# Update gate, update and stores of a graph layer in four equal pieces in place of three

**Profiler page.** One profiled execution on the slowest core, in us unless ns is written; L12 is line 12 of the kernel. 1 busy time (PEld: TensorE's weight loads), 2 busy tenths in 40 slices (PEclk: granted clock), 3 DMA queues, 4 the chain that ended last, 5 costly groups with the idle time before them and its releaser, 6 DMA issues.

```text
span 51.7 us, 777 instructions; the slowest of 8 cores (50.6 to 51.7 us)
## 1 busy us (share of the span) xinstructions
PE 45.6 (88%) x273; PEld 39.1 (76%) x273; DVE 40.5 (78%) x98; ACT 25.1 (49%) x44; POOL 4.7 (9%) x14
## 2 busy tenths in 40 slices
PE   1999997999799999999999999999999999997000
PEld 1999964582588888899987999988878878795000
DVE  3209999885999999999999899999592494859810
ACT  0270576095999990899201940435405505555100
POOL 4300767600000000000000000000000000000000
PEclk9999999999999999999999999999999999999965
DMA  0497889851269930000000000000000000000441
GB/s 0 146 230 133 198 272 307 291 224 43 29 254 412 419 121 6 0 0 0 0 0 0 0 0 0 13 0 0 0 0 0 0 0 0 0 0 0 181 168 57
DMA packets 1735, 4.52 MB, mean 88 GB/s; under 512 B 194, under 2 KB 1092, under 8 KB 1476
## 3 DMA queue, kind: packets, MB, share of 16 engines
q1 hardware_dynamic: 1440, 4.22, 26.2%
q10 hardware_dynamic: 292, 0.26, 1.6%
HBM read 3.96 MB, written 0.52 MB: 87 GB/s over the span
## 4 chain that ended last, share of the span: by engine, by line
PE 60%; DMA 20%; DVE 7%; issue 4%; SPq 2%; ACT 1%; DVEq 0%
PE bank L591 39%; DMA w_raw<-w 20%; PE bank L596 19%; DVE cand L411 3%; PE bank L652 2%; SPq L186 2%; DVE w_sum L384 1%; ACT tz L283 1%; DVE dif L473 1%; DVE final L417 1%; SPq L187 1%; DVEq L416 0%
## 5 line engine op out<-in xcount | busy, mean ns | idle before, releaser
L601 PE MATMUL bank<-ones 128*128 128x128 f32 x34 | 6.2, 362 | 1.0 <-DVE ones L419 1.0
L601 PEld LDWEIGHTS bank<-ones 128*128 128x128 f32 x34 | 5.9, 271 | 1.2 <-DVE ones L419 1.0
L596 PE MATMUL bank<-dif,w_sum 128*128 128x256 f32 x16 | 3.9, 383 | 0.4 <-DVE dif L473 0.4
L591 PE MATMUL bank<-xa_hi,wa_hi 128*128 128x256 f32 x14 | 4.0, 285 | 0.0
L591 PE MATMUL bank<-xa_lo,wa_hi 128*128 128x256 f32 x14 | 4.0, 285 | 0.0
L591 PE MATMUL bank<-xa_hi,wa_lo 128*128 128x256 f32 x14 | 4.0, 284 | 0.0
L252 ACT ACTIVATE bank<-bank 128x512 f32<-128x512 f32 x4 | 2.1, 589 | 3.4 <-PE bank L652 3.4
L596 PEld LDWEIGHTS bank<-dif,w_sum 128*128 128x128 f32 x16 | 2.9, 188 | 1.0 <-issue 0.6
L596 PE MATMUL bank<-mask,msg 128*128 128x256 f32 x16 | 3.6, 379 | 0.0
L591 PE MATMUL bank<-xb_hi,wb_hi 128*128 128x256 f32 x12 | 3.5, 294 | 0.0
L591 PE MATMUL bank<-xb_hi,wb_lo 128*128 128x256 f32 x12 | 3.4, 286 | 0.0
(11 more groups left out here) (127 smaller groups left out, 122.6 us busy)
## 6 DMA issues: line engine op xcount, KB each, us to landing
w_raw<-w SPq DMA_DIRECT2D x1, 1088.0 KB, 10.1
mask<-mask_t SPq DMA_DIRECT2D x1, 1024.0 KB, 5.7
wg_raw<-wg SPq DMA_DIRECT2D x1, 576.0 KB, 11.0
res<-x_chan SPq DMA_DIRECT2D x1, 512.0 KB, 8.0
xt<-x_tok ACTq DMA_DIRECT2D x2, 128.0 KB, 3.8
xt<-x_tok SPq DMA_DIRECT2D x2, 128.0 KB, 3.7
out<-final SPq DMA_DIRECT2D x1, 256.0 KB, 2.2
out<-final SPq DMA_DIRECT2D x2, 128.0 KB, 1.9
```

The costliest lines, as they stand in the source:

```text
L591: last = pe.matmul(out_, w, x, start=first and q == 0, stop=last_ and q == len(pairs) - 1)
L596: last = pe.matmul(out_, w, x, start=q == 0, stop=q == len(terms) - 1)
L601: pe.matmul(bank[B_WARM][:, 0:P], ones[:], ones[:], start=True, stop=True)
```

**Timings so far.**

| what (slowest core, before) | value |
|---|---|
| time, median of 3 runs | 54.22 us (54.09 to 54.33) |
| the profiled execution: time, span | 53.72 us, 51.7 us |
| TensorE busy | 45.6 us, 88% of the span |
| VectorE busy, ScalarE busy | 40.5 us, 25.1 us |
| last chain, from 42.78 us on | TensorE to 45.36, tanh from 45.38, then VectorE to 49.32 |
| update gate on TensorE, the first piece of 256 | 45.18 to 46.24 us |
| tanh (L283) of a piece: 512, 256 columns | 0.69, 0.47 us |
| `kept` and `update` of 512: starts | 46.10 and 46.90 us; VectorE idle for 0.58 us before the first |
| start of the first `kept` of 256 | 47.51 us |
| VectorE, start to start: `change`'s predecessor L400 (43.35) to L405 (43.96) | 0.61 us |
| stores: issue on the queue | 0.34 us each |
| stores: to landing, 256 KB and 128 KB | 2.2 and 1.9 us |

**Computes.**

```python
h = jnp.maximum(_layernorm(x, axis=-1), 0.0)
...
x_in = jnp.concatenate([x_conv, x_nmp], axis=-1)
gi = x_in @ w_ih.T + b_ih
gh = h @ w_hh.T + b_hh
gi_r, gi_z, gi_n = (gi[..., :d], gi[..., d:2 * d], gi[..., 2 * d:])
gh_r, gh_z, gh_n = (gh[..., :d], gh[..., d:2 * d], gh[..., 2 * d:])
r = jax.nn.sigmoid(gi_r + gh_r)
z = jax.nn.sigmoid(gi_z + gh_z)
nn_ = jnp.tanh(gi_n + r * gh_n)
out = x + (1.0 - z) * nn_ + z * h
```

**Modification.** The columns are cut into four pieces of one slot (256 columns), in the order 2, 3, 0, 1. The fourth piece gets bank 6, which the aggregation used before. TensorE gets nine matmuls more, ScalarE one activation, VectorE one `kept` and one `update`, SyncE one store of 128 KB and one wait, in place of the larger ones. `kept` of the first two pieces waits for the change of the first half, that of the last two for the second's.

```diff
-PIECES = [slice(HALF, TOK), slice(0, QB), slice(QB, HALF)]
+PIECES = [slice(k * QB, (k + 1) * QB) for k in (2, 3, 0, 1)]
...
-        B_R, B_IN, B_Z = (4, 5), (2, 0), (3, 1, 7)
+        B_R, B_IN, B_Z = (4, 5), (2, 0), (3, 1, 7, 6)
...
             def kept(q):
                 at = PIECES[q]
                 dve.wait_ge(tz_act, q + 1)
-                dve.wait_ge(e_done, min(q, 1) + 1)
+                dve.wait_ge(e_done, q // 2 + 1)
                 dve.scalar_tensor_tensor(cand[:, at], tz[:, at], 1.0, cand[:, at], ALU.subtract, ALU.mult).then_inc(nk_done, 1)
```

**Forecast.** TensorE was taken to bound the kernel up to the update gate's end, then the tail of last activation, VectorE's kept and update, and last store. Tail gain 0.34 us less 0.05: 54.22 - 0.29 = 53.93 us, range 53.70 to 54.25.

**Effect.** The edit saved 0.6% of the run time.

| | before | after |
|---|---|---|
| time, median (20 runs each, taken together) | 54.01 us (53.54 to 54.74) | 53.67 us (53.15 to 54.07) |
| ratio, after over before | | 0.994, 95% interval 0.9917 to 0.9962 |
| the profiled execution: time, span | 53.72 us, 51.7 us | 53.73 us, 51.8 us |
| second `change` (L405) to last `update` (L417), start to start | 4.07 us | 3.74 us |
| last `update`'s end to the end of the span | 2.3 us | 2.3 us |

The kernel became faster by 0.6%, 0.2 to 0.45 us of 54. The two profiled executions don't show it as a whole: their spans are 51.7 and 51.8 us, since in the one of after the slowest core came to the tail 0.5 us later, and the tail itself gave 0.33 us back. The tail, from the start of the second `change` on, is what can be compared, and it is the same on all cores of a kernel: 4.06 or 4.07 us on every core before, 3.74 or 3.75 us on every core after.

The account below looks back on a forecast made before the run.

Parts of the forecast that it names:

- Where it started: Whole kernel: the time before the change, taken as 54.22 us, from which 0.29 us was subtracted.
- The tail's gain: VectorE's queue at the end: four pieces in a row put the last update at 48.56 instead of 48.90, 0.34 us earlier.
- The last `kept` just behind the last tanh's end: End of VectorE's queue: the last kept starts at 48.03 us, just behind the last activation's end.
- Nine matmuls more cost TensorE nothing: Update gate on TensorE: 2.10 us for 512 columns, 1.06 for 256, so TensorE still ends near 47.5 us.
- 0.05 us of the gain taken back for a fourth store and more instructions: Whole kernel: 0.05 us taken off the 0.34 us gain for a fourth store and added instructions.
- the strongest way to the other side: Fourth store's issue, landing and wait, or instruction fetching, costs say 0.6 us; time about 54.5 us; chance of slower 0.06.
- The difference as a whole: Whole kernel: 0.29 us less than 54.22 us; chance 0.52 of faster by over 0.5%, 0.42 of within 0.5%.

**Why the prediction was right in its difference and missed the level.**

Three VectorE instructions make up the tail: `change` (the candidate less h, for a half of the columns), and per piece `kept` (that times the gate, once ScalarE's tanh of the piece is there) and `update` (the output, which is then stored).

The main cause of the measured 0.6%: in the kernel before, VectorE was behind at the end. It idled 0.58 us until the tanh of a 512-column piece came, and then had all of `kept` and `update` to do; the last `kept` began 0.40 us after the last tanh had ended. With a first piece of 256 columns it begins directly behind the candidate's `change`, and the last `update` starts 3.74 us after that `change` in place of 4.07 us. Leaving out one VectorE instruction of the kernel before, with its three pieces kept, brought that distance to 3.70 us (its time, 0.9959 of before, 0.9919 to 1.0, agrees but doesn't show it by itself); giving the changed kernel back one group of 512 columns for the first two pieces on TensorE alone, with all else in four pieces, brought it to 4.18 us and the time to 1.0035 of before (1.0007 to 1.0063).

The prediction's steps:

- **Where it started, the step that failed.** The sum was 54.22 - 0.29 = 53.93 us with a range down to 53.70. The 54.22 were the median of three runs, 54.09 to 54.33. Over 20 runs the same kernel's median is 54.01 us, and single runs lie between 53.54 and 54.74. The measured 53.67 us fall 0.03 us under the range: of the miss of 0.26 us against 53.93, 0.21 is this base (54.22 - 54.01), and 0.05 is the difference itself (0.34 in place of 0.29), as much as the sum had taken off the tail's gain for a fourth store. The 0.03 us alone are less than the uncertainty of the difference, some 0.12 us either way. The range was made round the term and treated the base as known, though the profiled execution of the same kernel, at 53.72 us, already lay 0.37 us under the lowest of the three. The base moves further still: over the 31 runs beside the experiments it was 53.65 us.
- **The tail's gain: right.** The last `update` was to start earlier against the second `change`. Forecast 0.34 us by counting VectorE's steps (first `kept` 0.61 us behind `change`, then three of 0.86, then 0.53). Measured 0.33: the steps were 0.61, 0.86, 0.86, 0.89 and 0.52 us.
- **"The last `kept` just behind the last tanh's end": right.** Forecast 0.06 us behind it, measured 0.04. The last step is 0.89 and not 0.86 because the tanh, not VectorE, ends it.
- **Nine matmuls more cost TensorE nothing: nearly.** Two pieces of 256 took 2.13 us where one of 512 took 2.10, and from the gate's first matmul to the last tanh it is 4.46 us in place of 4.42. Counted from the second `change`, the last tanh starts at 2.71 us in place of 2.67. That 0.04 us is what keeps the tail's gain at 0.33 where the kernel with one VectorE instruction left out had 0.37. At a granted clock of 1.00 (the 2.4 GHz level) in this stretch, the matmuls of 512 columns started 2.10/9 = 0.233 us apart, those of 256 0.118. The Trainium skill, TensorE: Matmul & The Clock Gate, Back-to-back issue gap, gives an isolated matmul of N columns a gap of N/2.4 + 2.5 ns at the higher clock; an estimate by that page for nine matmuls more is 9 x 2.5 = 22.5 ns. The trace is near it with its 30 ns, read from starts that are given to 10 ns. The spacings themselves don't agree: by the formula they would be 216 and 109 ns, an estimate by that page, and for a stream of weight loads and matmuls of 512 columns the same section states about 131 ns, where the trace has 233 and 118.
- **0.05 us of the gain taken back for a fourth store and more instructions: not found.** The changed kernel with the three old stores had a ratio of 0.9956 (0.9924 to 0.9988) against 0.994 (0.9917 to 0.9962) with four, and the kernel before with its first store cut in two 1.0029 (0.9984 to 1.0074). Whether a fourth store costs 0.1 us or nothing stays open. It is no 0.6 us: that the fourth store or the fetching of added instructions costs so much and makes the kernel slower, named as the strongest way to the other side, didn't occur.
- **The difference as a whole: inside the interval.** Forecast 0.29 of 54.22 is 0.53%; measured 0.6%, with 0.38% to 0.83% as the interval.

**What to carry to other kernels.**

When an engine stands idle waiting for a large piece and is then behind until the end, cut the first piece: it is the head of that engine's queue that has to come forward, and the piece's producer has to be cut with it (cut on ScalarE, VectorE and the stores alone it made the tail 0.11 us longer). Count the gain in starts, step by step, up to the next engine that would end the wait; here that bound was 0.37 us, and 0.33 were got. This is one kernel's result; cutting finer wasn't tried. For a time in absolute terms, put the spread of the base into the range: a term of 0.3 us is smaller than the range of single runs of the same kernel (1.2 us over 20).

**What the runs showed of the hardware that was not expected.**

**The cores' spread is there before the changed part.** The second `change` starts between 43.74 and 44.83 us on the cores before, and between 44.05 and 45.33 after, though nothing that it waits for was changed. The spread is there already at VectorE's first difference for the second convolution (L473). By its line, before (core 0, the slowest) and after (core 3, the slowest), first and last start in us:

```profile
L473 DVE TENSOR_TENSOR dif<-c x1: 716/716/716, 13.4 to 13.4; 128x544 f32<-128x544 f32 x1
```

```profile
L473 DVE TENSOR_TENSOR dif<-c x1: 717/717/717, 13.7 to 13.7; 128x544 f32<-128x544 f32 x1
```

It starts at 12.17 to 13.41 us over the cores before and at 12.63 to 13.75 after, and from it to the second `change` it is 31.4 to 31.6 us in both kernels. What lies ahead of it are the loads, the layer norm and the first convolution. In the kernel before the chain of waits has 20% of the span in the weights' load there, in the kernel after 10% in that of x. The traces show more than one way in: VectorE's first sum of the weights starts 1.21 us ahead of the difference on both these cores, but at 12.20 us before it had idled 0.70 us for the weights' load, while at 12.54 us after it came straight from work on the layer norm's result, with no such idle. That the loads' landing makes the spread is an argument from those chains; no run took it apart, and each kernel has one profiled execution, so that it also makes the spread from run to run isn't shown. What follows the last `update` adds a smaller spread, 2.3 to 2.9 us over the cores of either kernel.

**A VectorE instruction that waits for the one before it costs more than its neighbour.** `kept` and `update` are instructions of the same kind (SCALAR_TENSOR_TENSOR) on the same 128x256. In the kernel after, 46.45 to 46.80 us is `update` to an independent `kept`: 0.35 us. `kept` to the `update` that reads its result is 0.51 or 0.52 us (45.94 to 46.45, 48.55 to 49.07). The dependent step thus takes 0.16 to 0.17 us more, four times in the new queue. The Trainium skill, VectorE: DVE Perf Modes, The DRAIN you can't avoid, says that the next operation doesn't start until the pipe is empty, that one which isn't held starts earlier, and that eight copies took the same time with a semaphore after each as with one after the last. The trace agrees that one can start earlier: the independent instruction started 0.35 us in while its predecessor's 0.42 us were still running. The measurement on copies doesn't carry over to the dependent one: it waits on a semaphore for its predecessor's result, and started only after the 0.42 us were over. No run took that semaphore away, so the 0.17 us aren't divided between the result's being written and the semaphore. It was not tried what the kernel gains when these instructions are put in another order; after the change the last tanh bounds the last `kept` anyway.
